# Four graph layers on one core: a new order of every engine's stages, other spare transposes, and a wait for all eight heads

**Profiler page.** One profiled execution on the slowest core, in us unless ns is written; L12 is line 12 of the kernel. 1 busy time (PEld: TensorE's weight loads), 2 busy tenths in 40 slices (PEclk: granted clock), 3 DMA queues, 4 the chain that ended last, 5 costly groups with the idle time before them and its releaser, 6 DMA issues.

```text
span 1265.9 us, 26610 instructions
## 1 busy us (share of the span) xinstructions
PE 1234.8 (98%) x8295; PEld 1022.5 (81%) x8295; DVE 996.0 (79%) x4024; ACT 1011.6 (80%) x2785; POOL 914.4 (72%) x1870
## 2 busy tenths in 40 slices
PE   7899999999999999999999999999999999999987
PEld 6677888888888888888888888888888887888775
DVE  3577788787888788888778888888888877888865
ACT  3798787888888888888888888888888887878852
POOL 6677777868778778777777877877877778676641
PEclk9999999999999999999999999999999999999999
DMA  6001111110111110111111011110001120100000
GB/s 212 1 26 35 35 43 43 43 28 17 43 43 43 43 35 18 34 43 43 43 43 24 20 43 43 43 43 26 10 35 43 35 67 10 34 27 19 17 26 34
DMA packets 43580, 47.84 MB, mean 38 GB/s; under 512 B 11184, under 2 KB 38960, under 8 KB 43440
## 3 DMA queue, kind: packets, MB, share of 16 engines
q1 hardware_dynamic: 43440, 46.15, 12.7%
HBM read 37.62 MB, written 8.52 MB: 36 GB/s over the span
## 4 chain that ended last, share of the span: by engine, by line
PE 82%; DVE 7%; ACT 5%; POOL 3%; issue 1%; DMA 1%; DVEq 0%; ACTq 0%; POOLq 0%
PE ps L565 13%; PE ps L577 12%; PE ps L630 8%; PE ps L695 8%; PE ps L686 8%; PE ps L586 7%; PE ps L672 7%; PE ps L643 5%; PE ps L659 4%; PE ps L622 4%; PE ps L608 4%; PE ps L571 2%; DVE z L862 2%; ACT z L797 2%; POOL z L494 1%
## 5 line engine op out<-in xcount | busy, mean ns | idle before, releaser
L494 POOL TENSOR_SCALAR z<-z,rec 128x256 f32<-128x256 f32 x768 | 360.4, 489 | 137.0 <-DVE rec L941 122.1
L797 ACT ACTIVATE z<-z,neg_max 128x256 f32<-128x256 f32 x512 | 253.3, 499 | 32.2 <-DVE neg_max L930 31.8
L565 PE MATMUL ps<-ident,z 128*128 128x128 f32 x1792 | 237.3, 274 | 3.6 <-POOL z L494 2.6
L565 PEld LDWEIGHTS ps<-ident,z 128*128 128x128 f32 x1792 | 205.1, 141 | 26.7 <-POOL z L494 4.3
L930 DVE CUSTOM_DVE_ANT_0 z<-ps,mask_n 128x256 f32<-128x256 f32 x512 | 185.4, 417 | 50.8 <-PE ps L643 46.4
L862 DVE CUSTOM_DVE_ANT_0 z<-pT,mask_t 128x256 f32<-128x256 f32 x256 | 147.3, 632 | 2.6 <-DMA pT<-passing 2.6
L784 ACT ACTIVATE pT<-ps 128x1024 f32<-128x1024 f32 x128 | 129.6, 1017 | 24.5 <-PE ps L659 12.6
L791 ACT ACTIVATE z<-z,neg_max 128x256 f32<-128x256 f32 x256 | 126.4, 498 | 0.7
L586 PE MATMUL ps<-val,pT 128*128 128x259 f32 x512 | 123.1, 384 | 2.9 <-ACT pT L809 2.9
L672 PE MATMUL ps<-w_sb,hT 128*128 128x260 f32 x512 | 123.1, 384 | 1.5 <-ACT hT L746 1.3
L695 PE MATMUL ps<-w_sb,pT 128*128 128x258 f32 x512 | 118.8, 385 | 3.0 <-DVE pT L975 2.8
(11 more groups left out here) (88 smaller groups left out, 2643.4 us busy)
## 6 DMA issues: line engine op xcount, KB each, us to landing
pT<-passing SPq DMA_DIRECT2D x32, 512.0 KB, 4.6
x_in<-in_x SPq DMA_DIRECT2D x32, 256.0 KB, 5.1
qkT<-in_adj SPq DMA_DIRECT2D x32, 256.0 KB, 2.7
out<-x_run SPq DMA_DIRECT2D x32, 256.0 KB, 4.2
w_sb<-in_L_gnn_W SPq DMA_DIRECT2D x3, 256.0 KB, 6.3
w_sb<-in_L_gnn_W SPq DMA_DIRECT2D x1, 512.0 KB, 8.0
passing<-cols SPq DMA_DIRECT2D x32, 4.0 KB, 2.1
pT<-in_L_gnn_a SPq DMA_DIRECT2D x2, 128.0 KB, 5.2
```

The costliest lines, as they stand in the source:

```text
L494: made = op.tensor_scalar(z[s][:, h % 4, t, :], z[s][:, h % 4, t, :], factor(h, t), 0.0, ALU.mult, ALU.add)
L565: done = tr(halves(b)[:, m, t * P:(t + 1) * P], z[s][:, h % 4, t, m * P:(m + 1) * P], ident[:])
L797: made = fn(z[s][:, h % 4, t, :], z[s][:, h % 4, t, :], ACT.Exp, scale=-1.0, bias=neg_max1[s][:, h, t:t + 1], accum_out=sum1[s][:, h, t:t ...
```

**Timings so far.**

| what | value |
|---|---|
| time, median of 3 runs | 1269.85 us (1267.71 to 1269.88) |
| the profiled execution's own time | 1267.8 us |
| its span in the profile | 1265.9 us |
| TensorE busy with matmuls | 1234.8 us (98%) |
| TensorE busy with weight loads (beside the matmuls) | 1022.5 us (81%) |
| VectorE, ScalarE, GpSimd busy | 996.0, 1011.6, 914.4 us |
| mean granted TensorE clock | 0.998 of full speed |
| share of TensorE in the chain that ended last | 82% |

**Task.**

```python
h = jnp.maximum(_layernorm(x, axis=-1), 0.0)
x = x + _L0_gnn_ref(h, L0_gnn_W, L0_gnn_a, adj)          # one head: h@W, leaky(s_i+s_j), mask, softmax over rows, att@Wh, leaky
h = jnp.maximum(_layernorm(x, axis=-1), 0.0)
x = x + _L1_gnn_ref(h, adj, Wq, Wk, Wv, Wo)              # 8 heads of 32: q@k^T, mask, softmax, @v, relu, @Wo
h = jnp.maximum(_layernorm(x, axis=-1), 0.0)
x = x + _L2_gnn_ref(adj, h, W1, att_src1, ..., W2, ...)  # 4 heads of 128, elu, then 1 head of 256
h = jnp.maximum(_layernorm(x, axis=-1), 0.0)
x = x + _L3_gnn_ref(h, adj, w_src, w_dst, b)             # one head, values are h itself
```

**Change tried.** All planned times are replaced: `TIMES`, `START` and the lists `OWN`, and with them the order of the stages on each engine and the PSUM banks. The number of spare transposes ahead of certain stages changes. GpSimd's stage `dn`, which opens the diagonal of a mask, waits for the score stage of each of the eight heads and no longer for that of the last head alone, as the heads' order is now another. The operations of the stages stay as they are. The first numbers of a list in `OWN` are TensorE's stages in the order of `TIMES["PE"]`.

```diff
-            "PE": (("hT0", 440.17), ("pj0", 452.33), ("mt", 452.97), ("rw0", 453.46), ("ou0", 461.51),
-                ("hT1", 467.03), ("k", 468.99), ("q", 469.46), ("S0", 474.35), ("tz0", 484.2), ("S1", 489.83),
-                ("tz1", 491.82), ("v", 499.32), ("tz2", 499.64), ("su0", 500.59), ("tz3", 501.26), ("su1", 505.19),
-                ("wo", 507.34), ("hT2", 513.62), ("xl1", 517.8), ("xl0", 522.28), ("tz2_1", 559.81),
-                ("tz2_0", 568.72), ("s2_1", 572.36), ("s2_0", 576.54), ("pj3", 578.86), ("rw3", 583.89),
-                ("tz2b", 587.71), ("ou3", 592.67), ("rw4", 616.87), ("tz3b", 622.75), ("ou4", 624.29)),
...
+            "PE": (("hT0", 548.93), ("pj0", 562.89), ("mt", 563.02), ("rw0", 565.02), ("ou0", 572.22),
+                ("hT1", 577.74), ("q", 580.57), ("k", 581.05), ("S0", 585.91), ("tz0", 595.2), ("S1", 600.77),
+                ("tz1", 604.3), ("v", 610.42), ("tz2", 610.62), ("su0", 611.99), ("tz3", 612.21), ("su1", 616.09),
+                ("wo", 618.99), ("hT2", 624.97), ("xl1", 627.41), ("xl0", 632.74), ("tz2_1", 669.23),
+                ("tz2_0", 680.07), ("s2_1", 684.02), ("s2_0", 684.92), ("pj3", 691.31), ("rw3", 695.91),
+                ("tz2b", 698.72), ("ou3", 703.45), ("rw4", 728.18), ("tz3b", 732.43), ("ou4", 736.02)),
...
-        START = (0.0, 38.38, 77.3, 115.92, 154.1, 193.01, 231.45, 270.05, 308.72, 347.24, 385.85, 424.45, 463.05,
-            501.6, 540.19, 578.74, 617.34, 655.98, 694.51, 733.07, 771.7, 810.23, 848.84, 887.42, 925.9, 964.69,
-            1002.97, 1041.6, 1080.07, 1118.39, 1157.13, 1195.77)
+        START = (0.0, 38.49, 77.38, 116.03, 154.14, 193.05, 231.54, 270.22, 308.97, 347.62, 386.25, 424.95, 463.66,
+            502.22, 540.99, 579.61, 618.27, 656.9, 695.52, 734.3, 772.98, 811.59, 850.21, 888.9, 927.46, 966.36,
+            1004.64, 1043.26, 1081.72, 1120.0, 1158.76, 1197.44)
...
-            31: (1643.81, 1647.06, 1647.42, 1652.61, 1660.29, 1671.98, 1672.85, 1673.29, 1676.47, 1687.28, 1681.99,
-                1693.0, 1690.01, 1698.68, 1699.74, 1702.96, 1706.5, 1714.46, 1747.84, 1747.9, 1747.88, 1787.84,
-                1803.05, 1810.18, 1819.59, 1858.6, 1868.96, 1975.07, 1992.24, 1999.95, 2027.85, 2027.89, 1405.17,
...
+            31: (1761.27, 1761.42, 1767.92, 1767.86, 1773.23, 1787.65, 1789.14, 1790.37, 1792.82, 1802.51, 1800.57,
+                1811.83, 1806.74, 1825.63, 1831.04, 1831.69, 1848.58, 1873.3, 1901.58, 1902.67, 1902.67, 1962.14,
+                1978.12, 1962.4, 2011.9, 2063.12, 2068.29, 2088.05, 2132.74, 2268.77, 2282.15, 2296.4, 1333.03,
...
         SPARE_TURNS = {
-            ("hT0", 0): 50, ("pj0", 0): 11, ("hT0", 1): 4, ("ou0", 1): 15, ("hT1", 0): 9, ("tz0", 0): 9, ("tz1", 0): 3,
-            ("tz2b", 29): 4, ("ou3", 29): 3, ("pj3", 30): 15, ("tz2_0", 31): 6, ("tz3b", 30): 5, ("rw4", 31): 33,
-           
+            ("hT0", 0): 49, ("pj0", 0): 10, ("ou0", 1): 13, ("tz1", 0): 4, ("pj3", 30): 10, ("rw3", 30): 3, ("tz2_1", 31): 4,
+            ("tz3b", 30): 6, ("rw4", 31): 7,
...
                 elif name == "dn":
-                    pool.wait_ge(dve_steps[s], at["z1_7", g])
+                    for h in range(HEADS1):
+                        pool.wait_ge(dve_steps[s], at[f"z1_{h}", g])
                     open_diagonal(s, mask_n[s])
```

**Predicted.** The prediction took TensorE alone to bound the middle and booked nothing there; 1269.85 us less 1 us (head) and 4 us (tail) gave 1264.9 us. It forecast 1264.5 us, range 1257 to 1271 us.

**Outcome.** About level: a run takes 0.29% more time than it did.

| what | before | changed |
|---|---|---|
| median of 20 runs | 1267.63 us (1266.62 to 1269.97) | 1271.47 us (1269.82 to 1274.14) |
| ratio to before | | 1.0029, 95% interval 1.0022 to 1.0036 |
| profiled execution's span | 1265.9 us | 1270.2 us |

A forecast was written before the change was run, and what follows sets the result against it.

The forecast's parts named there:

- The booked sum: Whole kernel: 1269.85 us less 1 us at the head and 4 us at the tail, 1264.9 us.
- TensorE alone bounds the middle: Middle, 400 to 600 us: TensorE busy 200.00 of 200 us, tiling changes four times per graph in both orders; nothing booked.
- At the head I count 1 us gained: Head, first 40 us: TensorE idles 8.0 us, but loads and the first norms come first under any plan; 1 us gained.
- Fewer spare transposes are not gains of themselves: Both ends: 25 fewer at the head, 3.3 us, and 36 fewer at the tail, 4.8 us, not gains of themselves.
- At the tail 4 us are won by the order: Tail: the last graph's dependent chain of 56.6 us, with graph 29's products as filler, gains 4 us.
- The filler: Tail: the new order uses graph 29's products as filler in the last graph's chain, part of the 4 us booked.
- The strongest way to the other side: Middle waits for scaled rows, 0.1 to 0.2 us per graph, plus tail loss: about 1276 us; slower by over 0.2%: 0.15.
- The other half: Tail: fewer spare transposes let the clock fall, losing a few us; part of the slower case of about 1276 us.

**Why the prediction of 1264.5 us was wrong.**

The change makes the kernel 3.8 us slower (1271.47 against 1267.63 us, ratio 1.0029). Forecast was a gain: 5 us were booked on the 1269.85 us of the first three runs, which were themselves 2.2 us above the median of 20. The booked sum gave 1264.9 us; the last 0.4 us down to 1264.5 us had no term.

The cause is in two places of the new order, where TensorE stands for GpSimd. In the middle, TensorE takes a stage that is not wholly ready ahead of one that is, nine times, 3.0 us in all. In the head, a GpSimd stage stands ahead of the norm that TensorE waits for; there TensorE waits 1.9 us longer than before and then runs at a lower clock, which costs about 1.7 us, 3.6 of the head's 4.9 us. The shorter tail pays 3.6 us back. With both places eased the kernel takes 1266.67 us, less than before. From the 5 us booked as gain to the 4.3 us lost between the profiled spans it is 9.3 us: the head is 5.9 us of it, the middle 3.0 us and the tail 0.4 us.

- **"TensorE alone bounds the middle, and the changes between tilings are as many as before, so book nothing": right in both reasons, wrong in the sum.** The 32-row score matmuls take 73.3 us in all, 73.0 us before, and those with 32 columns 68.5 us in both. TensorE's rows go from full-size matmuls to those of 32 rows or columns, or back, 254 times before and 252 times in the changed kernel, so these changes explain no loss. The Trainium skill, "TensorEngine Tiling (Array Packing)", Key Properties, says that a change of tiling mode drains TensorE; by that rule both kernels pay the drain about equally often, and no run here measures it alone. What failed is the step from "same work, always busy" to "same time". An engine at 200.00 of 200 us has no slack to absorb a wait, and the new order makes one: in nine graphs `tz3b`, the transposition of the fourth layer's scores, stands ahead of `hT1`, a transposition of a later graph, and its second half waits 0.34 us for GpSimd. The graphs' spacing rises by that, from 37.44 to 37.78 us for most of them. With that one planned time moved by 0.4 us, so that `hT1` always goes first, 17 graphs take 636.3 us in place of 639.3 us (636.3 us before) and the kernel takes 1268.93 us.
- **"At the head I count 1 us gained, as loads and first norms come first whatever is planned": wrong, and the largest miss.** The head loses 4.9 us by graph 9. Up to 70 us the new order is no slower: an estimate that counts each matmul at the spacing at which such matmuls follow one another in the traces gives it about 1 us more work done by then. But at 74 to 79 us TensorE stands 3.15 us in three waits, where the old order has one of 1.21 us, and its clock falls to 1.2 GHz for about 3.3 us, about 1.7 us lost. A GpSimd stage of 0.91 us, put ahead of the norm that TensorE waits for, starts it: with that stage behind the norm, and the middle's wait gone too, the clock stays full there, and the kernel takes 1266.67 us instead of 1268.93 us. That is 1.1 us faster than the kernel before (ratio 0.9989, 0.9981 to 0.9998), so the new plan with these two places eased is a small gain. About 1.4 us of the head's delay remain at graph 9 (330.94 against 329.53 us), and what makes them was not tried. These figures do not add up to 4.9 us, as two profiles of the same head differ by up to 1 us from the first graph on.
- **"Fewer spare transposes are not gains of themselves": wrong at the tail.** With the old 167 back in the new order the kernel takes 1274.38 us, 2.9 us more, nearly all behind graph 31's first layer. At the head they change almost nothing: the clock falls all the same.
- **"At the tail 4 us are won by the order, with graph 29's products as filler": the size was near, the reason is not shown.** The chain of the last graph shrinks from 56.6 to 51.9 us, and the tail gives back 3.6 us, also with the old head in front of it. But with the old spare transposes back, most of that is gone (2.9 us by the medians), so the gain needs the smaller number of them. And about 1.5 us of it is the clock: the old order's tail ran at a mean of 0.94 between 1200 and 1230 us, the new one at 1.00, and behind the new head the old tail kept full clock and gave 1.0 us back. The filler was not tested. That the 4 us booked came out near 3.6 us is in part luck.
- **The strongest way to the other side, waits of 0.1 to 0.2 us per graph for scaled rows: waits of this size did come in the middle.** They measured 0.175 us per graph, though for the fourth layer's scores and not for scaled rows. The other half was misplaced: the clock fell in the head, with waits, and not in the tail for want of spare transposes. Its time, 1276 us, counted no gain at the tail. Slower had a chance of only 0.15, though with TensorE always busy any misplaced stage goes straight into the time.

In all four profiled kernels that have the new head with its waits as they are, TensorE's clock is at the lower level near 79 us (means of 0.57 to 0.71 over 78 to 82 us); in the two with the old head, and the two with the GpSimd stage behind the norm, it is not. In the changed kernel TensorE is busy 4.59 of the 8 us up to 78 us, then the clock falls; TensorE is busy 3.16 of the next 3.40 us from 77.9 us, and then the clock is full again. The Trainium skill, "TensorE: Matmul & The Clock Gate", Part 1, says that the throttled state is the default and that activity lifts it, and the traces agree in this much. Why the clock falls there, and not behind a wait of 1.80 us at 1089.8 us in the same kernel, stays open.

**What to carry to other kernels.**

Where one engine is busy all the time, a new order can hardly win in the middle but can easily lose: compare the spacing of a milestone instruction over many repetitions, and where it takes two values (37.44 and 37.78 us), look at what stands differently in the two. Here the planned times of the two stages are 154.69 us apart, and the planned starts of graphs four apart differ by 154.43 to 154.77 us, so which stage went first was left to chance; put the one whose input is surely ready first, by a clear margin. While the pipeline fills, look at what an engine off the chain does just ahead of the operation that the busy engine waits for, and reckon that a wait may cost more than its length, as TensorE's clock can fall with it (0.6 us less wait, 2.3 us less time).

**What the runs showed of the hardware.**

- In six of the eight profiles TensorE's clock fell for one stretch of a few microseconds (in two places in the changed kernel with the old spare transposes), each time behind a stretch with idle, but at a place that a small change of order moves: 78 us, 1224 us, 1237 us or 1085 us. Matmuls take up to about twice as long there: sixteen products with 258 columns 4.16 us, in part at the lower clock, in place of 3.65 us, and eight with 256 columns 3.23 us in place of 1.89 us.
- Whether the clock falls differs between executions of one kernel. Of 36 runs of the kernel before in two later series, 23 have a mean clock of 1.000 and take 1266.64 to 1268.09 us; the 13 with 0.998 or 0.999 take 1268.72 to 1270.36 us. One profile of it shows only one of the two cases.
- Two orders that each run well, joined at graph 14, cost 13 to 14 us over six graphs in either sense. A splice of two schedules was a poor way here to time their halves, but its trace still shows them on either side of the seam.
